# A feature-crossing tower: layers 1 and 2 with samples on partitions instead of channels on partitions

### Which function is being tuned?

```python
# x: (2048, 16, 256), gathered rows of 16 embedding tables; Ws: (3, 16, 256); all float32
xk, outs = x, []
for i in range(3):
    z = einsum('bfe,bge->bfge', x, xk).reshape(B, 256, 256)      # all products of two features
    z = swapaxes(z, 1, 2)                                        # (b, e, f*g)
    z = einsum('bcl,oc->bol', z, Ws[i]) + bs[i][None, :, None]   # contracts e; stays apart for each (f, g)
    z = sum(relu(z), axis=-1)                                    # (b, 16): clipped, then summed over (f, g)
    outs.append(z)
    xk = broadcast_to(z[:, :, None], (B, 16, 256))               # the next layer's second factor
h = concatenate([concatenate(outs, 1), dense_ctx], 1)            # (b, 64)
h = relu(h @ W_top1 + b_top1); h = relu(h @ W_top2 + b_top2); y = h @ W_top3
```

### What does the change do?

Layers 1 and 2 now have samples on partitions. U is computed as before, copied by ScalarE (`keep_u`), transposed by TensorE (`turn_u`, four transposes) and copied into the order (layer, o, f) by four ScalarE instructions (`keep_turned_u`). Layer 0's sums are made with the clipped values as the stationary operand and a 16-column pick matrix as the moving one, so that they come out as samples by o. VectorE multiplies z and U with broadcasts on the free axis, eight outputs o of 16 x 16 products in an instruction. ScalarE clips and sums each output's 256 products in one instruction with an accumulator (`layer_sum`, eight instructions a piece, 32 a tile), and copies the layer 1 result to where layer 2's product reads it (`keep_z`). `repeat_z`, `add_layer`, the moves of U and z by DMA, the zeroing at the start and the constants `select` and `pick12` are gone. Both layers of a tile now run in the next tile's time, the fourth piece's sums in the tile after that; after the last tile there is one step. The rings are 5 and 3. The top layers take a transpose of the sums as a job of their own (8 jobs instead of 7), and chunks 12 to 13 and 14 to 15 run at the end.

```diff
-RING = 4
-ZRING = 2
-NZ = NK
+RING = 5
+ZRING = 3
+HALF = O // 2
+NZ = 4
+LAYER_AFTER = (2, 3, 8, 10)
+NIN = L * O + DENSE
...
-CHUNKS = [(0, 4), (4, 4), (8, 4), (12, 2), (14, 1), (15, 1)]
+CHUNKS = [(0, 4), (4, 4), (8, 4), (12, 2), (14, 2)]
 NCHUNK = len(CHUNKS)
-NJOBS = 7
-SHARE = 3
+NJOBS = 8
...
             def layer_product(s, i):
                 n = NZ * s + i
-                if i == 0:
-                    if s < NB:
-                        dve.wait_ge(u_here[s % 2], 16 * NK * (s // 2 + 1))
-                    if s:
-                        dve.wait_ge(u_next[s % 2], 16 * NK * ((s + 1) // 2))
-                dve.wait_ge(z_done, n + 1)
+                layer, half = i // 2, i % 2
+                if layer == 0:
+                    dve.wait_ge(u_ready, s + 1)
+                    dve.wait_ge(added, NG * (s + 1))
+                else:
+                    dve.wait_ge(z1_ready, s + 1)
                 if n >= ZRING:
-                    dve.wait_ge(zadded, n - ZRING + 1)
-                nc.vector.tensor_tensor(piece(zprods[:, n % ZRING, :]), over_f(z_bank(s, i)[:, :]),
-                                        over_g(u_sb[:, s % 2, :]), ALU.mult).then_inc(zprods_ready, 1)
+                    dve.wait_ge(zsummed, n - ZRING + 1)
+                z = ps_z[s % 2][:, O * layer:O * (layer + 1)]
+                u = u_sb[:, s % 2, layer, HALF * half:HALF * (half + 1), :]
+                into = zprods[:, n % ZRING, :].rearrange("p (o g f) -> p o g f", o=HALF, g=F)
+                nc.vector.tensor_tensor(into, z.unsqueeze(1).unsqueeze(3).to_broadcast([P, HALF, F, F]),
+                                        u.unsqueeze(2).to_broadcast([P, HALF, F, F]),
+                                        ALU.mult).then_inc(zprods_ready, 1)
             for t in range(NB):
-                for i in range(NZ):
-                    product(t, 2 * i)
-                    product(t, 2 * i + 1)
-                    if t:
-                        layer_product(t - 1, i)
-                if t == 0:
-                    dve.wait_ge(xt_ready, NK * NC)
-                    for d in range(1, FB):
-                        inner_product(nc.vector, 0, d, 0).then_inc(first_inner_ready, 1)
-                for n in range(2 * NZ, NP):
+                for n in range(NP):
+                    if t == 0 and n == 2 * NZ:
+                        dve.wait_ge(xt_ready, NK * NC)
+                        for d in range(1, FB):
+                            inner_product(nc.vector, 0, d, 0).then_inc(first_inner_ready, 1)
                     product(t, n)
-            for s in (NB - 1, NB):
-                for i in range(NZ):
-                    layer_product(s, i)
+                    if t and n in LAYER_AFTER:
+                        layer_product(t - 1, LAYER_AFTER.index(n))
+            for i in range(NZ):
+                layer_product(LAST, i)
...
-            def keep_sums(s):
-                act.wait_ge(sum_cleared, 1)
-                act.wait_ge(added, NG * min(s + 1, NB))
-                if s:
-                    act.wait_ge(zadded, NZ * s)
-                if s >= 2:
-                    act.wait_ge(z_moved, moved(s - 1))
-                nc.scalar.activation(zs[:, s % 2, :], ps_sum[:, 0:P], ACT.Copy).then_inc(zs_ready, 1)
             def keep_u(s):
                 act.wait_ge(u_done, s + 1)
-                if s:
-                    act.wait_ge(u_here[(s - 1) % 2], 16 * NK * ((s - 1) // 2 + 1))
-                    act.wait_ge(u_next[s % 2], 16 * NK * ((s + 1) // 2))
-                nc.scalar.activation(u_all[:, :], ps_misc[:, :], ACT.Copy).then_inc(u_ready, 1)
-            def layer_clip(s, i):
+                nc.scalar.activation(u_all[:, :], ps_misc[:, :], ACT.Copy).then_inc(u_kept, 1)
+            def keep_turned_u(s):
+                act.wait_ge(u_turned, s + 1)
+                if s >= 2:
+                    act.wait_ge(zprods_ready, NZ * (s - 1))
+                for j in range(NK):
+                    u = ps_misc[:, :].rearrange("p (i j l o) -> p j l o i", i=FB, j=NK, l=2)[:, j, :, :, :]
+                    last = nc.scalar.activation(u_sb[:, s % 2, :, :, FB * j:FB * (j + 1)], u, ACT.Copy)
+                last.then_inc(u_ready, 1)
+            def layer_sum(s, i):
                 n = NZ * s + i
+                layer, half = i // 2, i % 2
                 act.wait_ge(zprods_ready, n + 1)
-                z = zprods[:, n % ZRING, :]
-                nc.scalar.activation(z, z, ACT.Relu, bias=bias12_sb[:, 0:1]).then_inc(zclip_ready, 1)
+                for m in range(HALF):
+                    o = O * layer + HALF * half + m
+                    z = zprods[:, n % ZRING, FF * m:FF * (m + 1)]
+                    last = nc.scalar.activation(z, z, ACT.Relu, bias=bias12_sb[:, o:o + 1],
+                                                accum_out=zt[:, s, O + o:O + o + 1])
+                last.then_inc(zsummed, 1)
+            def keep_z(s):
+                act.wait_ge(zsummed, NZ * s + 2)
+                nc.scalar.activation(ps_z[s % 2][:, O:2 * O], zt[:, s, O:2 * O], ACT.Copy)
+                nc.scalar.activation(zt[:, s, 0:O], ps_z[s % 2][:, 0:O], ACT.Copy).then_inc(z1_ready, 1)
...
-            for t in range(NB + 2):
-                steady, steps = t < NB, t >= 1
-                if 1 <= t <= NB:
+            for t in range(NB):
+                steps, more, jobs = t >= 1, t + 1 < NB, top_jobs(t)
+                if steps:
+                    evacuate(t, 1, 1)
                     clip(t - 1, "C")
-                if 1 <= t < NB:
-                    evacuate(t, 1, 1)
-                if steps:
-                    keep_sums(t - 1)
-                if t >= NB:
-                    for i in range(NZ):
-                        layer_clip(t - 1, i)
-                        for n, j, _ in top_jobs(t)[SHARE * i:SHARE * (i + 1)]:
-                            top(n, j)
-                    continue
                 evacuate(t, 3, 0)
                 evacuate(t, 3, 1)
+                if t >= 2:
+                    layer_sum(t - 2, 3)
+                keep_u(t)
+                square(t, 0)
+                keep_turned_u(t)
+                square(t, 1)
                 if steps:
-                    layer_clip(t - 1, 0)
-                keep_u(t)
-                square(t)
+                    layer_sum(t - 1, 0)
                 clip(t, "A")
                 if steps:
-                    layer_clip(t - 1, 1)
+                    layer_sum(t - 1, 1)
+                    keep_z(t - 1)
                 clip(t, "squares")
-                jobs = top_jobs(t)
-                first_layer = len(jobs) == 4
                 if jobs:
                     act.wait_ge(top_loaded, 16 * NTOP)
-                if first_layer:
-                    top(*jobs[0][:2])
-                    top(*jobs[1][:2])
-                if t + 1 < NB:
+                early = 3 if len(jobs) > 1 else 0
...
                 clip(t, "B")
                 if steps:
-                    layer_clip(t - 1, 3)
+                    layer_sum(t - 1, 2)
                 clip(t, "inner")
-                if t + 1 < NB:
+                if more:
                     evacuate(t + 1, 1, 0)
-            keep_sums(NB + 1)
+            clip(LAST, "C")
+            layer_sum(LAST - 1, 3)
+            for n, j in top_jobs(NB):
+                top(n, j)
+            layer_sum(LAST, 0)
+            layer_sum(LAST, 1)
+            keep_z(LAST)
+            layer_sum(LAST, 2)
+            layer_sum(LAST, 3)
             for j in range(NJOBS):
                 top(NCHUNK - 1, j)
...
             def add_sums(t, group):
                 n = clipped(t, group) - 1
                 pe.wait_ge(clip_ready, n + 1)
-                if group == "A" and t:
-                    pe.wait_ge(zs_ready, t)
+                if group == "A" and t >= 2:
+                    pe.wait_ge(zprods_ready, NZ * (t - 1))
                 count = {"squares": 2, "inner": 3}.get(group, FB)
                 for i in range(count):
-                    last = nc.tensor.matmul(ps_sum[0:ROWS, 0:P], pick0_sb[:], relus[:, n % RELUS, P * i:P * (i + 1)],
+                    last = nc.tensor.matmul(ps_z[t % 2][:, 0:O], relus[:, n % RELUS, P * i:P * (i + 1)], pick0_sb[:],
                                             start=(group == "A" and i == 0), stop=(group == "C" and i == count - 1))
-                    if i == count - 1:
-                        last.then_inc(added, 1)
-                    yield
-            def repeat_z(s, i):
-                if i == 0:
-                    pe.wait_ge(zs_ready, s + 1)
-                if NZ * s + i:
-                    pe.wait_ge(zprods_ready, NZ * s + (i if s < NB - 1 else 0))
-                if s == NB - 1 and i:
-                    pe.wait_ge(pair_ready, NP * NB)
-                for g in range(FB):
-                    last = nc.tensor.matmul(z_bank(s, i)[:, P * g:P * (g + 1)], select_sb[:, FB * i + g, :],
```

(141 more changed lines are left out.)

163 lines of the change are left out of this document (51 added, 112 removed).

### Where does the old version spend its time?

How to read it: one execution, slowest core, us unless ns; L and a number is a source line. 1 busy time by engine, 2 the same in 40 slices (tenths; PEclk the granted TensorE clock), 3 DMA queues, 4 the chain that set the end, 5 groups by cost and what they waited for, 6 DMA issues and landing times.

```text
span 754.7 us, 15530 instructions
## 1 busy us (share of the span) xinstructions
PE 628.9 (83%) x6768; PEld 353.5 (47%) x6768; DVE 585.9 (78%) x267; ACT 344.9 (46%) x385; POOL 452.2 (60%) x305
## 2 busy tenths in 40 slices
PE   2699888888787898988897889989888889986666
PEld 1255454444445454545454444545444454543455
DVE  0999797979798897979796988979796979973040
ACT  1435363644445364546443463546463453523333
POOL 6788887685849586775758495866758450700000
PEclk9999899999999999999999999999999999998676
DMA  6432212122121313030212213030312200000000
GB/s 215 115 89 77 76 54 84 46 72 56 53 74 39 91 25 105 12 105 26 84 46 57 67 36 92 18 113 11 99 32 71 55 7 10 10 11 1 1 3 1
DMA packets 21999, 42.27 MB, mean 56 GB/s; under 512 B 9158, under 2 KB 11289, under 8 KB 21788
## 3 DMA queue, kind: packets, MB, share of 16 engines
q0 software_dynamic: 12288, 33.57, 15.5%
q1 hardware_dynamic: 9644, 7.70, 3.9%
HBM read 36.15 MB, written 0.01 MB: 48 GB/s over the span
## 4 chain that ended last, share of the span: by engine, by line
PE 58%; ACT 15%; DVE 14%; issue 9%; POOL 2%; DMA 1%; ACTq 0%; DVEq 0%
PE ps L503 18%; DVE prods L306 14%; PE ps L574 11%; ACT zprods L396 10%; PE ps L561 9%; PE ps L482 6%; PE ps L622 5%; PE ps L588 4%; PE ps L546 4%; PE ps L609 2%; POOL gathered L227 2%; ACT xt L350 2%; ACT relus L371 2%; ACT zs L383 1%; DVE zprods L319 1%
## 5 line engine op out<-in xcount | busy, mean ns | idle before, releaser
L306 DVE TENSOR_TENSOR prods<-ps,xt 128x2048 f32<-128x2048 f32 x192 | 429.2, 2283 | 12.4 <-ACT xt L350 10.7
L227 POOL DMA_INDIRECT gathered<-in_tbl,idx x256 | 246.7, 964 | 78.4 <-issue 74.4
L215 POOL TENSOR_TENSOR inner<-xt 128x3072 f32<-128x3072 f32 (+2 forms) x45 | 205.3, 4591 | 124.1 <-ACT xt L350 124.0
L319 DVE TENSOR_TENSOR zprods<-ps,u_sb 128x2048 f32<-128x2048 f32 x68 | 155.5, 2289 | 126.2 <-PE ps L561 107.3
L503 PE MATMUL ps<-prods,w_sb 128*32 128x512 f32 x1536 | 214.6, 608 | 16.3 <-DVE prods L306 15.4
L574 PE MATMUL ps<-zprods,pick_sb 128*32 128x128 f32 x2176 | 116.1, 299 | 64.4 <-ACT zprods L396 62.6
L350 ACT ACTIVATE xt<-ps 128x512 f32<-128x512 f32 x128 | 74.5, 595 | 198.4 <-PE ps L482 164.1
L396 ACT ACTIVATE zprods<-zprods,bias_sb 128x2048 f32<-128x2048 f32 x68 | 135.5, 1992 | 12.1 <-DVE zprods L319 12.1
L574 PEld LDWEIGHTS ps<-zprods,pick_sb 128*32 128x32 f32 x2176 | 93.2, 119 | 97.4 <-ACT zprods L396 93.2
L482 PE MATMUL ps<-ident,gathered 128*128 128x128 f32 x512 | 81.8, 290 | 24.3 <-DMA gathered<-in_tbl,idx 19.2
L482 PEld LDWEIGHTS ps<-ident,gathered 128*128 128x128 f32 x512 | 58.0, 146 | 90.9 <-issue 88.3
(11 more groups left out here) (24 smaller groups left out, 151.9 us busy)
## 6 DMA issues: line engine op xcount, KB each, us to landing
gathered<-in_tbl,idx POOLq DMA_INDIRECT x256, 2.7
u_sb<-u_all SPq DMA_DIRECT2D x128, 32.0 KB
ztop<-zs SPq DMA_DIRECT2D x109, 8.0 KB, 1.7
select_sb<-in_select SPq DMA_DIRECT2D x1, 1024.0 KB, 5.8
wt<-in_w_top SPq DMA_DIRECT2D x2, 512.0 KB, 8.3
idx<-in_ids SPq DMA_DIRECT2D x1, 128.0 KB, 2.2
ztop<-in_dense SPq DMA_DIRECT2D x1, 128.0 KB, 6.0
ident<-in_identity SPq DMA_DIRECT2D x1, 64.0 KB, 2.0
```

Source lines behind the costliest of these rows:

```text
L215: return engine.tensor_tensor(into, x[:, :, :, 0:n], x[:, :, :, P * d:P * d + n], ALU.mult)
L227: pool.indirect_dma_start(out=gathered[:, t % 2, f, :], out_offset=None, in_=tables[f], in_offset=bass.IndirectOffsetOnAxis(ap=idx[:, F * ...
L306: nc.vector.tensor_tensor(piece(prods[:, (NP * t + n) % RING, :]), over_f(x_bank(g, c)[:, :]), over_g(columns(t, f, c)), ALU.mult).then_in ...
L319: nc.vector.tensor_tensor(piece(zprods[:, n % ZRING, :]), over_f(z_bank(s, i)[:, :]), over_g(u_sb[:, s % 2, :]), ALU.mult).then_inc(zprods ...
```

### How long did it take before?

| | before |
|---|---|
| time, median of 3 | 756.01 us |
| the profiled execution | 756.48 us |
| its span | 754.7 us |
| TensorE busy | 628.9 us (83%), 6768 matmuls |
| VectorE busy | 585.9 us (78%), 267 instructions |
| ScalarE busy | 344.9 us (46%), 385 instructions |
| GpSimd busy | 452.2 us (60%) |
| chain that ended last, by engine | TensorE 58%, ScalarE 15%, VectorE 14%, issue 9% |

### Faster or slower?

The edit cost 4.1% of the run time.

The changed kernel took 787.04 us (median of 4 runs, 785.4 to 788.23) beside 756.26 us for the kernel before; the ratio is 1.0406, 95% interval 1.0385 to 1.0427. It is slower by 4%. The profiled execution after has a span of 784.7 us.

A forecast was written before the change was run, and what follows sets the result against it. The prediction took VectorE's stream (36.6 us of a 41.4 us tile) as the bound. With tiles of about 39 us gaining 36 us and the end 35 us, 755 - 36 - 35 = 684 us, 8 times in 10 between 655 and 722.

The forecast's parts named there:

- the 39 that the forecast gave every tile: Time per tile after the change: about 39 us against 41.4 before, a gain of 15 × 2.4 = 36 us.
- VectorE's stream bounds the tile: In each tile, VectorE's 16 products of 2.28 us fill 36.6 of 41.4 us; the change leaves that 36.6.
- 32 sums at 0.40 to 0.60 us: ScalarE, per tile: four clips become 32 sums of 256 elements, adding 13 to 19 us; total 28 to 34 us.
- That is under VectorE's 36.6, but in series: I allow 1 to 4 us: ScalarE's 28 to 34 us fits a tile, but the third layer product waits 1 to 4 us for two rows.
- Removing the pick matmuls and the repeats of z gains: TensorE loses the layers' pick matmuls (116.1 us in all), the repeats of z, and the waits for them.
- the 71 that the forecast gave the whole change: Whole kernel: gains of 36 us over the tiles and 35 us at the end, taking 755 to 684 us.
- The end takes about 48 us instead of 83: After the last pair product: one layer step instead of two extra ones, about 48 us against 83, gaining 35 us.
- A lower clock, counted in the range: TensorE with more gaps may get a lower clock; no size of its own, counted in the 655 to 722 us.
- The rival for a slower time, 820 us by sums of 1 us each: ScalarE needs 47 us per tile and becomes the bound, kernel about 820 us; chance of any slower result 0.07.

### Why was the prediction wrong?

Forecast was 684 us, 655 to 722, with a chance of 0.92 for faster. Measured were 787 us, 4% slower than the 756 of before.

The main cause: tiles in which a job of the top layers runs took 47.9 us on average instead of the 39 that the forecast gave every tile. That is 89 us in ten tiles, of the 101 by which the profiled execution (784.7 us) exceeds the forecast. The forecast gave these jobs no term in the tile. With the jobs taken out of the tiles and run at the end, the same ten tiles took 39.97 us each.

The jobs alone are not dear: in the kernel before, tiles with one took 41.7 us and tiles without 40.9. In the changed kernel ScalarE has rows of eight sums (3.9 us each) ahead of the clips for which TensorE waits, both at the job and at the contractions behind it. Put in another order, with no work taken away, the kernel took 728 us, and in a better one (with the last four tiles' top layers as one chunk, which showed no clear gain of its own) 706 us. With one plain clip of 2 us for each row and the sums left out, in the order of the change, it took 687 us. So the place and the length of the rows are the larger part of the excess. They are not all of it: in that last run tiles with a job still took 41.3 us against 35.8 without, and in the three tiles with five jobs at once (51.1 to 51.5 us) the best order left 47.5.

Point by point.

- "VectorE's stream bounds the tile." VectorE's price was nearly right: forecast were 36.6 us a tile, and 16 products take 35.2 where nothing waits. Wrong as what would set the tile: in the chain that ended last VectorE has 4%, ScalarE 41%. Before the change, too, that chain had 58% TensorE and 14% VectorE.
- "32 sums at 0.40 to 0.60 us." Right: 0.49 us from start to start, 15.7 us a tile. ScalarE's busy time, 28 us in a tile without a job and 28.5 to 31.4 in one with it, lay within the forecast 28 to 34.
- "That is under VectorE's 36.6, but in series: I allow 1 to 4 us." This is the step that failed. It compared a sum of busy times with another engine's, allowed one wait, that of layer 2's product for layer 1's sums, and took 2.4 us for it in every tile. Beyond VectorE's 35.2 us a tile without a job took 5.4 us and one with a job 12.7. The waits that decided are others: TensorE waits for the clip of the first four pair products (3.4 us) and for the clip of the squares at a job (2.8 us), each behind a row of sums, and at the next tile VectorE waits for an evacuation (6.5 to 9.2 us behind a tile with a job). That the tiles without a job came out near the forecast, 40.6 us against 39, is partly luck: the products were put 1.4 us too high and the waits 3 us too low.
- "Removing the pick matmuls and the repeats of z gains." It did. With one plain clip for each row the change took the kernel from 756 to 687 us, a gain of 70, about the 71 that the forecast gave the whole change. With the sums put into the kernel before, that kernel took 926 us, and the rest of the change is worth 139 us from there. The longer rows themselves cost 170 us there and 100 in the changed kernel; the forecast had 36 in its allowance.
- "The end takes about 48 us instead of 83." Right in kind: 54.9 us.
- "A lower clock, counted in the range." The mean granted clock did fall, from 0.959 to 0.874. Dummy matmuls in a wait raised it to 0.926 and brought back 4.6 us, all of it in tiles without a job; the tiles with one took 48.1 us at a clock of 0.92 and 47.9 at 0.86. So the clock is not what makes those slow. What a clock as high as before would bring there is not shown.
- The rival for a slower time, 820 us by sums of 1 us each, named the right engine by the wrong road. The sums were not dearer than thought; what stood behind them was not reckoned with.

What stays open: how the 89 us divide between the waits at the jobs themselves and the longer way of everything behind them. The two moves of single waits (the two clips ahead of the rows; the jobs later in the tile) gave 33 and 25 us alone and 9 together, so no such split is given. Nor is it shown what holds the three tiles with five jobs: in the kernel after, VectorE waits in one of them (tile 9) 4.0, 2.6 and 1.7 us for contractions that TensorE makes between the jobs, and no change of order brought these tiles below 47 us.

### What carries over to other kernels?

Busy time against busy time is no forecast for engines that work in order and hand work to each other several times a tile: follow one tile through all of them, and ask of each new block of work what stands behind it and who waits for that. Do it for every kind of tile, also for those in which some other job shares a PSUM bank with the changed stage. When a long row of small instructions is moved to an engine that serves others, put the instructions that others wait for ahead of it; the same work here ran in 787, 728 and 706 us by order (and one merged chunk) alone. Read the trace again after each move: a row that leaves one chain of waits enters another, and moving a single row into the next tile made this kernel 21 us slower.

### What did the runs show of the hardware?

- An activation with an accumulator is two instructions in the trace: the activation (504 ns) and a read of the accumulator (198 ns), which overlap, so that one sum of 128x256 takes 0.49 us from start to start. Eight take 3.93 us where one clip of the same 128x2048 took 2.0 us.
- Swapping the operands of layer 0's sums, clipped values stationary and 16 columns moving, saved nothing: 544 matmuls of 16 columns were 84.6 us busy with 78.5 us of weight loads; before, 128 columns moving, 76.2 and 55.5 us. The mean clock was lower after; where it was full, eight of them took 1.06 us in both kernels.
- Behind waits of 3 to 5 us the next matmuls ran at the lower of the clock's two levels, 1.2 instead of 2.4 GHz: in the kernel after, a contraction of 8 matmuls soon behind a wait of 3.4 us took 1.94 us at a granted clock of 0.50 (193.83, tile 4), another in the same tile 1.07 (184.10). The Trainium skill, "TensorE: Matmul & The Clock Gate", section "HAM oscillation — how this bites in real kernels", describes waits for DMA that bring the clock down again and again in a loop; the trace agrees for waits on ScalarE, with a mean clock of 0.83 to 0.92 in the tiles.
